# Projecting the keys third instead of fourth in an attention kernel whose projections run inside the attention of the step before

## The chip, the core and the metric

The kernel runs on one core of a Trainium2 chip. The core has TensorE (matrix products, called PE in the profile), VectorE (DVE), ScalarE (ACT), GpSimd (POOL) and SyncE (SP, which here issues the transfers). Each works through a queue of its own, and they meet at semaphores. The metric is the device time of one execution in microseconds (us). The kernel before took 1477.26 us, the median of three runs (1475.74 to 1477.37).

## The reference, cut to what matters

One transformer block in float32 on an input of 4 batches, 512 positions and 512 features: an adaptive layer norm, attention with 32 query heads and 8 key and value heads, and a second layer norm with a mixture of low-rank experts. The change touches the attention alone:

```python
q = (x @ wq).reshape(B, S, N_Q_HEADS, HEAD_DIM)      # 4 query heads for each key head
k = (x @ wk).reshape(B, S, N_KV_HEADS, HEAD_DIM)
v = (x @ wv).reshape(B, S, N_KV_HEADS, HEAD_DIM)
q, k = _rope(q, pos), _rope(k, pos)
...
scores = jnp.einsum('bqhgd,bshd->bhgqs', qg, k) * sm_scale
allowed = (j <= i) & (j > i - SLIDING_WINDOW)         # a window of 128 keys
...
attn = jax.nn.softmax(scores, axis=-1)
out = jnp.einsum('bhgqs,bshd->bqhgd', attn, v).reshape(B, S, N_Q_HEADS * HEAD_DIM)
return out @ wo
```

`_rope` turns the two halves of a head against each other: t1 cos - t2 sin beside t1 sin + t2 cos.

## The kernel before, in words

**Halves.** Every operand of a matrix product is held as a high half (a rounded copy, made by ScalarE) and a low half (what is left, made by GpSimd or VectorE). A product of two values is three matmuls: high by high, high by low, low by high.

**Steps and quarters.** There are 16 groups, one for each key head and pair of batches, and two steps in a group, one for each batch `b`. A step has four quarters `r`, one for each block of 128 queries. In a quarter TensorE does in this order (`group`, from line 574): the scores of the next block, a stretch of projection matmuls for the next step (`gap(2 * r)`), the product of probabilities and values (PV, lines 617 to 633), a second stretch (`gap(2 * r + 1)`), the turning of the next probabilities, and the output projection (line 647). So the projections of the next step, 6 x 12 matmuls in the order of `PROJ` and cut at `CUTS`, are spread over the attention of this one. In quarter 3 the next scores are already those of the next step: heads 0 to 2 before `gap(6)`, head 3 behind it (lines 608 to 615).

**The way of a slot.** Each query head or key head that was projected has a slot `i` from 0 to 4 in `PROJ` (V is slot 5 and isn't rotated). Its rotation goes round the engines: ScalarE copies its two halves of the rows crosswise into `swap` (`swap_halves`, lines 730 and 731), GpSimd multiplies `swap` by the sine (`rotate_sin`, line 1391; for slot 4 VectorE does it, line 1084), VectorE makes the cosine product into `rot` (`rotate_cos`, line 1041) and the sum (`rotate_sum`, line 1046), ScalarE casts the high half (`rope_to_hi`, line 735), and GpSimd subtracts it for the low half (`rope_lo`, line 1395; for slot 4 VectorE, `last_rope_lo`, line 1192). There are two `rot` and two `swap` buffers, used in turn: a slot's cosine product waits until the low half of the slot two before it is done (line 1040).

`DONE` says where: slot 0 late in quarter 0, slots 1 and 2 early and late in quarter 1, slots 3 and 4 early and late in quarter 2. Before, slot 2 is query head 2 and slot 3 is the key head. The queries have two buffers (`q2`), used by steps in turn; the keys have one (`kT`), which the current step reads for the last time in the scores at the start of quarter 2.

**The order on the other engines in quarter 2.** ScalarE: the four exponentials (`exps`), the swap of slot 3, the cast of the attention output (line 905), the swap of slot 4, the cast of slot 3, a cast of the probabilities (line 751), the cast of slot 4. VectorE: fold and maximum of the scores, an output addition, the probabilities, cosine product of slot 3, low half of the attention output (`output_lo`, line 1198), sum of slot 3, in some groups a product with gate rows (`gate_rows`, line 1104, in the groups `first0`, `first1` and `pre`), then cosine product, sine product and sum of slot 4, low half of the probabilities (line 1070), low half of slot 4. GpSimd: sine product of slot 3, low half of slot 3, two masked copies of the probabilities (`place_probs`, line 1402), and in steps with `b` = 0 the low half of a piece of weights.

**The waits of the first scores.** Each slot's halves are counted by two semaphores, `rope_hi` and `rope_done`, in the order of the slots. For the scores in quarter 3 TensorE waits for the high halves of slots 0 to 3 and the low halves of slots 0 to 2, does the two products of heads 0 and 2 that don't need K's low half, waits for that, and goes on; head 3 waits for slot 4's low half (lines 449 to 463):

```python
pe.wait_ge(rope_hi, s * 5 + 4)
pe.wait_ge(rope_done, s * 5 + 3)
for h in (0, 2):
    term(h, 0, 0, start=True)
    term(h, 1, 0)
pe.wait_ge(rope_done, s * 5 + 4)
for h in (0, 2):
    term(h, 0, 1, stop=True)
```

**Weights.** SyncE loads a group's weights while the group before runs; ScalarE and GpSimd split them in ten pieces (four of the output projection, six of Q, K and V, `split_pieces`), and TensorE waits for a count of pieces (`w_split`) at the head of each projection of the step `b` = 1.

## Time and profile before

| | |
|---|---|
| median of 3 runs | 1477.26 us (1475.74 to 1477.37) |
| profiled execution | 1474.42 us |
| its span, first to last instruction | 1472.7 us |
| mean granted TensorE clock | 0.997 |
| TensorE busy | 1431.1 us, 97% of the span |
| weight loads of TensorE | 1182.9 us, 80% |
| VectorE busy | 1054.6 us, 72% |
| ScalarE busy | 801.7 us, 54% |
| GpSimd busy | 740.3 us, 50% |

The profile is one execution; its rows give start and length of each instruction. In a timeline a row says start in us from the start of the span, length in us, engine, line of the kernel, operation, the tile that is written and those that are read, their shape, and how many instructions are drawn together; in brackets how long the engine stood idle before it and what ended that, where it did. PE rows are matmuls, PEld rows the loads of their weights. The ends of matmuls are modelled, so their starts are the better measure.

### The profile page before, as it was taken

To read this page: it belongs to the slowest core of one execution; us is meant where nothing else is said; L and a number is where in the kernel's file an instruction comes from. 1 tells how busy PE (TensorE), PEld (TensorE's weight loads), DVE (VectorE), ACT (ScalarE), POOL (GpSimd) and SP (SyncE) were. 2 spreads that over 40 slices of the span, in tenths; PEclk is the share of its full clock that TensorE was granted. 3 is DMA by queue.
4 is the path that set the end of the run, shared out by engine and by line. 5 is a ranking of instruction groups with operands and counts; after the bars stand their busy time and mean duration, and the time that the engine had idled before them with its cause. 6 is when DMAs were issued, how large, how long until landed. Compare 5 with 4: busy or idle time off the path is not lost.

```text
span 1472.7 us, 22421 instructions
## 1 busy us (share of the span) xinstructions
PE 1431.1 (97%) x7364; PEld 1182.9 (80%) x7364; DVE 1054.6 (72%) x1770; ACT 801.7 (54%) x2120; POOL 740.3 (50%) x646
## 2 busy tenths in 40 slices
PE   6899999999999999999999999999999999998998
PEld 4688888888888888878888888888888888877787
DVE  6787677677677777767777776777776777877764
ACT  3555555555555555566555555555555555555441
POOL 4555645555455645556554554545455554543021
PEclk9999999999999999999999999999999999999999
DMA  9401010101001010100201010100101010100011
GB/s 352 160 1 44 30 43 28 43 28 41 30 0 43 29 44 29 43 30 30 78 24 43 30 44 28 43 28 4 58 10 43 28 43 29 44 1 1 1 58 58
DMA packets 48751, 64.25 MB, mean 44 GB/s; under 512 B 5790, under 2 KB 22302, under 8 KB 48684
## 3 DMA queue, kind: packets, MB, share of 16 engines
q1 hardware_dynamic: 48684, 63.41, 13.2%
q8 instruction: 36, 0.59, 0.2%
q14 instruction: 31, 0.25, 0.1%
HBM read 59.21 MB, written 4.19 MB: 43 GB/s over the span
## 4 chain that ended last, share of the span: by engine, by line
PE 72%; DVE 9%; ACT 7%; POOL 6%; issue 5%; DMA 1%; SPq 0%; DVEq 0%; POOLq 0%; ACTq 0%
PE rings L437 27%; PE p_w L647 18%; PE p_s L444 11%; PE p_o L623 5%; PE p_o L632 3%; POOL kT_lo L1395 3%; PE p_t L475 3%; ACT p_s L744 2%; POOL swap L1391 2%; DVE p_s L1055 1%; DVE nmax L1057 1%; ACT swap L731 1%; ACT swap L730 1%; PE rings L588 1%; PE rings L569 1%
## 5 line engine op out<-in xcount | busy, mean ns | idle before, releaser
L437 PE MATMUL rings<-hT,wq_s_hi 128*128 128x512 f32 x1024 | 324.7, 394 | 2.3 <-DVE rot L1041 1.4
L1391 POOL TENSOR_TENSOR swap<-swap,tab 128x512 f32<-128x512 f32 x129 | 167.6, 1299 | 254.0 <-ACT swap L731 254.0
L744 ACT ACTIVATE p_s<-p_s,nmax 128x128 f32<-128x128 f32 x512 | 174.8, 342 | 166.8 <-DVE nmax L1057 166.8
L1046 DVE TENSOR_TENSOR rot<-rot,swap 128x512 f32<-128x512 f32 x160 | 180.7, 1129 | 62.0 <-POOL swap L1391 56.3
L437 PEld LDWEIGHTS rings<-hT,wq_s_hi 128*128 128x128 f32 x1024 | 188.5, 189 | 38.2 <-DVE rot L1041 1.8
L647 PE MATMUL p_w<-wo_s_hi,oT_hi 128*128 128x512 f32 x512 | 212.2, 415 | 4.2 <-DVE oT_lo L1198 2.4
L647 PE MATMUL p_w<-wo_s_hi,oT_lo 128*128 128x512 f32 x512 | 201.4, 393 | 0.0
L647 PE MATMUL p_w<-wo_s_lo,oT_hi 128*128 128x512 f32 x512 | 200.4, 391 | 0.0
L437 PE MATMUL rings<-hT,wq_s_lo 128*128 128x512 f32 x512 | 200.2, 391 | 0.0
L735 ACT CAST q_hi<-rot 128x512 fp32r<-128x512 f32 x128 | 79.6, 622 | 198.2 <-DVE rot L1046 197.5
L1041 DVE TENSOR_TENSOR rot<-rings,tab 128x512 f32<-128x512 f32 x160 | 110.5, 690 | 65.8 <-ACT swap L731 64.0
L1409 POOL TENSOR_TENSOR wo_s_lo<-wo_in,wo_s_hi 128x512 fp32r<-128x512 f32 x64 | 81.3, 1291 | 151.0 <-ACT wo_s_hi L738 150.9
L444 PE MATMUL p_s<-kT_hi,q_hi 128*128 128x256 f32 (+1 forms) x512 | 144.9, 286 | 1.8 <-POOL q_lo L1395 1.0
L444 PE MATMUL p_s<-kT_hi,q_lo 128*128 128x256 f32 (+1 forms) x512 | 142.7, 282 | 0.0
L444 PE MATMUL p_s<-kT_lo,q_hi 128*128 128x256 f32 (+1 forms) x512 | 138.7, 284 | 3.7 <-POOL kT_lo L1395 0.6
L1395 POOL TENSOR_TENSOR q_lo<-rot,q_hi 128x512 fp32r<-128x512 f32 x97 | 125.4, 1293 | 3.3 <-ACT q_hi L735 3.3
L730 ACT COPY swap<-rings 64x512 f32<-64x512 f32 x160 | 93.4, 584 | 59.3 <-PE rings L437 56.9
L647 PEld LDWEIGHTS p_w<-wo_s_hi,oT_hi 128*128 128x128 f32 x512 | 96.5, 189 | 36.2 <-issue 19.9
L905 ACT CAST oT_hi<-p_o 128x512 fp32r<-128x512 f32 x128 | 76.0, 594 | 79.1 <-PE p_o L632 77.6
L751 ACT CAST pT_hi<-p_t 128x512 fp32r<-128x512 f32 x128 | 74.8, 584 | 74.4 <-PE p_t L475 72.7
L647 PEld LDWEIGHTS p_w<-wo_s_hi,oT_lo 128*128 128x128 f32 x512 | 96.4, 188 | 22.2
L1409 POOL TENSOR_TENSOR wq_s_lo<-wq_in,wq_s_hi 128x512 fp32r<-128x512 f32 x64 | 82.2, 1307 | 63.2 <-ACT wq_s_hi L738 63.2
(226 smaller groups left out, 3226.8 us busy)
## 6 DMA issues: line engine op xcount, KB each, us to landing
wq_in<-in_L_attn_wq SPq DMA_DIRECT2D x16, 1024.0 KB, 5.5
wo_in<-in_L_attn_wo SPq DMA_DIRECT2D x16, 1024.0 KB, 5.2
acc<-in_L_attn_x SPq DMA_DIRECT2D x7, 1024.0 KB, 9.8
wm<-in_L_wmod SPq DMA_DIRECT2D x6, 1024.0 KB, 13.7
wk_in<-in_L_attn_wk SPq DMA_DIRECT2D x16, 256.0 KB, 5.8
wv_in<-in_L_attn_wv SPq DMA_DIRECT2D x16, 256.0 KB, 6.2
out<-rot SPq DMA_DIRECT2D x8, 256.0 KB, 2.0
out<-yo SPq DMA_DIRECT2D x8, 256.0 KB, 2.0
```

The lines of the kernel that those rows point to most:

```text
L437: mm = pe.matmul(dst[:, :], lhs, hT[b_next][rhs][:, k, :], start=(at == 0), stop=(at == MM - 1))
L444: return pe.matmul(p_s[:, h, 0:P if r == 0 else 2 * P], q2[parity][a][:, h, r * P:(r + 1) * P], kT[w][:, keys_before(r)], start=start, sto ...
L647: mm = pe.matmul(p_w[:, :], oT[a][:, h * P:(h + 1) * P], wo_s[w][:, h, :], start=(h == 0 and i == 0), stop=(h == GQ - 1 and i == 2))
L730: nc.scalar.copy(swap[par][0:64, :], src[64:128, :])
L735: nc.scalar.copy(dst, rot[par][:, :]).then_inc(rope_hi, 1)
L744: nc.scalar.activation(p_s[:, h, 0:P], p_s[:, h, 0:P], ACT.Exp, bias=nmax[:, h:h + 1], accum_out=rsum[:, h:h + 1]).then_inc(exped, 1)
L905: nc.scalar.copy(oT[0][:, :], p_o[:, :]).then_inc(o_hi, 1)
L1041: nc.vector.tensor_tensor(rot[par][:, :], src[:, :], cos, ALU.mult).then_inc(proj_freed, 1)
L1046: nc.vector.tensor_tensor(rot[par][:, :], rot[par][:, :], swap[par][:, :], ALU.add).then_inc(rope_sum, 1)
L1391: nc.gpsimd.tensor_tensor(swap[par][:, :], swap[par][:, :], sin, ALU.mult).then_inc(sin_done, 1)
L1395: nc.gpsimd.tensor_tensor(dst, rot[par][:, :], hi.bitcast(F32), ALU.subtract).then_inc(rope_done, 1)
L1409: nc.gpsimd.tensor_tensor(piece[0], piece[1], piece[2].bitcast(F32), ALU.subtract).then_inc(w_split, 1)
```

## The change

The order of the projections becomes Q0, Q1, K, Q2, Q3, V (`RING`, `PROJ`), so K is slot 2 and query head 2 is slot 3. The pieces of weights are split in the same order. Slot 2's rotation runs where it ran, late in quarter 1, but for K the high half is cast in quarter 2 behind the exponentials, and the low half subtracted in quarter 2 behind GpSimd's sine product of slot 3, since the current step reads `kT` until then. TensorE's first scores wait for slots 0 to 2 in full; heads 2 and 3 each wait for their own high half, do two products, and wait for their own low half.

```diff
@@ -46,9 +46,9 @@
 THETA = 10000.0
 
 
-RING = ["VT", "Q0", "Q1", "Q2", "K", "Q3", "V"]
+RING = ["VT", "Q0", "Q1", "K", "Q2", "Q3", "V"]
 RING_START = 2 * KT + 6
-PROJ = ["Q0", "Q1", "Q2", "K", "Q3", "V"]
+PROJ = ["Q0", "Q1", "K", "Q2", "Q3", "V"]
 ROTATED = [name for name in PROJ if name != "V"]
 
 DONE = {0: [[], [0]], 1: [[1], [2]], 2: [[3], [4]], 3: [[], []]}
@@ -58,8 +58,6 @@
 CUTS = [0, 9, 18, 28, 39, 51, 60, 65, 72]
 
 WO_PIECES, QKV_PIECES = GQ, GQ + 2
-NAMES = ["Q0", "Q1", "Q2", "Q3", "K", "V"]
-PIECE = {name: i for i, name in enumerate(NAMES)}
 PIECES = WO_PIECES + QKV_PIECES
 MOD2 = [3, 4, 2, 5]
 
@@ -279,7 +277,7 @@
 
         def q_or_k(half, parity, i):
 
-            return kT[half][:, :] if PROJ[i] == "K" else q2[parity][half][:, PIECE[PROJ[i]], :]
+            return kT[half][:, :] if PROJ[i] == "K" else q2[parity][half][:, int(PROJ[i][1]), :]
 
         def keys_before(r):
 
@@ -304,8 +302,8 @@
             wo_p = [(wo_s[half][:, h, :], wo_in[:, h, :], wo_s[0][:, h, :]) for h in range(GQ)]
             q_p = [(wq_s[half][:, :, h * HD:(h + 1) * HD], wq_in[:, :, h * HD:(h + 1) * HD],
                     wq_s[0][:, :, h * HD:(h + 1) * HD]) for h in range(GQ)]
-            kv_p = [(w[half][:, :, :], w_in[:, :, :], w[0][:, :, :]) for w, w_in in ((wk_s, wk_in), (wv_s, wv_in))]
-            return wo_p, q_p + kv_p
+            k_p, v_p = [(w[half][:, :, :], w_in[:, :, :], w[0][:, :, :]) for w, w_in in ((wk_s, wk_in), (wv_s, wv_in))]
+            return wo_p, q_p[0:2] + [k_p] + q_p[2:4] + [v_p]
 
 
         QKV_AFTER = {(0, 2): [0], (0, 3): [1, 2, 3], (1, 0): [4, 5]}
@@ -426,11 +424,11 @@
                     if at == 0:
                         pe.wait_ge(proj_freed, n - 1)
                         if pieces is not None:
-                            pe.wait_ge(w_split, pieces + (PIECE[PROJ[i]] + 1))
+                            pe.wait_ge(w_split, pieces + (i + 1))
                     if PROJ[i] in ("K", "V"):
                         lhs = (wk_s if PROJ[i] == "K" else wv_s)[w][:, k, :]
                     else:
-                        h = PIECE[PROJ[i]]
+                        h = int(PROJ[i][1])
                         lhs = wq_s[w][:, k, h * HD:(h + 1) * HD]
                     if rows is not None and i == 0 and term == 1:
                         pe.wait_ge(h_done, rows + (k + 1))
@@ -448,20 +446,16 @@
                         pe.wait_ge(probs_ready, k)
                         if r == 0:
 
-                            pe.wait_ge(rope_hi, s * 5 + 4)
+                            pe.wait_ge(rope_hi, s * 5 + 3)
                             pe.wait_ge(rope_done, s * 5 + 3)
-                            for h in (0, 2):
-                                term(h, 0, 0, start=True)
-                                term(h, 1, 0)
-                            pe.wait_ge(rope_done, s * 5 + 4)
-                            for h in (0, 2):
-                                term(h, 0, 1, stop=True)
-                            heads = [h for h in heads if h not in (0, 2)]
                     for h in heads:
-                        if r == 0 and h == GQ - 1:
-                            pe.wait_ge(rope_done, s * 5 + 5)
+                        late = r == 0 and h >= 2
+                        if late:
+                            pe.wait_ge(rope_hi, s * 5 + (h + 2))
                         term(h, 0, 0, start=True)
                         term(h, 0, 1)
+                        if late:
+                            pe.wait_ge(rope_done, s * 5 + (h + 2))
                         mm = term(h, 1, 0, stop=True)
                     if heads[-1] == GQ - 1:
                         mm.then_inc(scores_ready, 1)
@@ -755,7 +749,7 @@
                     for i in QKV_AFTER.get((b, r), []) if not last else []:
                         act.wait_ge(wqkv_loaded, G * 48 + 96)
 
-                        act.wait_ge(proj_ready, ring_at(G, 0, NAMES[i]) + 1)
+                        act.wait_ge(proj_ready, ring_at(G, 0, PROJ[i]) + 1)
                         weight_hi(qkv_hi[i])
 
                 def spare_out(name):
@@ -886,6 +880,10 @@
                                     weight_hi(piece)
                             if r < QB - 1:
                                 exps(k + 1)
+                            if r == 2 and not idle:
+                                i = PROJ.index("K")
+                                act.wait_ge(scores_ready, k + 2)
+                                rope_to_hi(rope_at(G, b, i), (1 + b + i) % 2, q_or_k(0, 1 - b, i))
                             if r == 0:
                                 act.wait_ge(vd_ready, step(G, b) + 1)
                                 nc.scalar.copy(vd[0][:, :, :], v_diff[:, :, :]).then_inc(vd_hi, 1)
@@ -919,7 +917,8 @@
                             if not (idle and r == QB - 1):
                                 probs_hi(k + 1)
                             for i in blocks[r][1]:
-                                rope_to_hi(rope_at(G, b, i), (1 + b + i) % 2, q_or_k(0, 1 - b, i))
+                                if PROJ[i] != "K":
+                                    rope_to_hi(rope_at(G, b, i), (1 + b + i) % 2, q_or_k(0, 1 - b, i))
                             if r < QB - 1:
                                 next_weights(G, b, r, last)
                             if kind == "ln":
@@ -1435,9 +1434,12 @@
                             for i in blocks[r][0] + blocks[r][1]:
                                 if i != SIN_ON_DVE:
                                     rotate_sin(rope_at(G, b, i), (1 + b + i) % 2)
+                            if r == 2 and not idle:
+                                i = PROJ.index("K")
+                                rope_lo(rope_at(G, b, i), (1 + b + i) % 2, q_or_k(1, 1 - b, i), q_or_k(0, 1 - b, i))
                             for part in (0, 1):
                                 for i in blocks[r][part]:
-                                    if i != SIN_ON_DVE:
+                                    if i != SIN_ON_DVE and PROJ[i] != "K":
                                         rope_lo(rope_at(G, b, i), (1 + b + i) % 2, q_or_k(1, 1 - b, i), q_or_k(0, 1 - b, i))
                                 if part == 0 and r < QB - 1 and not idle:
                                     place_probs(slot(G, b, r + 1))
```

## Rows read from the trace of the kernel before

**Rows 1.** The page's first part: busy time, share of span, instructions.

```profile
PE 1431.1 (97%) x7364; PEld 1182.9 (80%) x7364; DVE 1054.6 (72%) x1770; ACT 801.7 (54%) x2120; POOL 740.3 (50%) x646
```

**Rows 2.** Line 444, the scores: idle time before them until what (us, times).

```profile
  DVE q_lo L1192: 13.0, 32
  POOL kT_lo L1395: 8.2, 32
```

**Rows 3.** Timeline of TensorE, 300 to 392 us.

```profile
334.97 0.48 PE L647 MATMUL p_w<-wo_s_hi,oT_hi 128*128 128x512 f32 x1
...
337.82 0.22 PE L444 MATMUL p_s<-kT_hi,q_hi 128*128 128x128 f32 x1
...
338.11 0.27 PE L444 MATMUL p_s<-kT_hi,q_lo 128*128 128x128 f32 x1
338.51 0.44 PE L444 MATMUL p_s<-kT_lo,q_hi 128*128 128x128 f32 x2
...
339.12 0.69 PE L437 MATMUL rings<-hT,wv_s_hi 128*128 128x512 f32 x2
...
340.44 0.33 PE L444 MATMUL p_s<-kT_hi,q_hi 128*128 128x128 f32 x1
340.60 0.28 PE L444 MATMUL p_s<-kT_lo,q_hi 128*128 128x128 f32 x1
...
340.82 0.45 PE L623 MATMUL p_o<-pT_hi,v_hi 128*128 128x512 f32 x1
```

**Rows 4.** Chain of waits, 600 to 700 us: start, length, what.

```profile
672.57 0.95 PE p_s L444 x9
```

**Rows 5.** Timeline of GpSimd, 312 to 355 us.

```profile
325.81 1.29 POOL L1395 TENSOR_TENSOR q_lo<-rot,q_hi 128x512 fp32r<-128x512 f32 x1
...
333.01 1.29 POOL L1391 TENSOR_TENSOR swap<-swap,tab 128x512 f32<-128x512 f32 x1 [2.70 <-ACT swap L731]
336.71 1.74 POOL L1395 TENSOR_TENSOR kT_lo<-rot,kT_hi 128x512 fp32r<-128x512 f32 x1 [2.41 <-ACT kT_hi L735]
```

**Rows 6.** Timeline of VectorE, 312 to 355 us.

```profile
325.98 1.67 DVE L1046 TENSOR_TENSOR rot<-rot,swap 128x512 f32<-128x512 f32 x1 [0.77 <-POOL swap L1391]
...
333.58 0.69 DVE L1198 TENSOR_TENSOR oT_lo<-p_o,oT_hi 128x512 fp32r<-128x512 f32 x1
334.43 0.69 DVE L1046 TENSOR_TENSOR rot<-rot,swap 128x512 f32<-128x512 f32 x1 [0.15 <-POOL swap L1391]
336.02 0.69 DVE L1041 TENSOR_TENSOR rot<-rings,tab 128x512 f32<-128x512 f32 x1 [0.90 <-ACT swap L731]
336.63 0.68 DVE L1084 TENSOR_TENSOR swap<-swap,tab 128x512 f32<-128x512 f32 x1
337.43 1.57 DVE L1046 TENSOR_TENSOR rot<-rot,swap 128x512 f32<-128x512 f32 x1
...
339.69 0.69 DVE L1192 TENSOR_TENSOR q_lo<-rot,q_hi 128x512 fp32r<-128x512 f32 x1
```

**Rows 7.** Tile kT_lo, K's low half: shortest, median, longest in ns.

```profile
L1395 POOL TENSOR_TENSOR kT_lo<-rot,kT_hi x32: 1297/1741/1817, 45.4 to 1337.5; 128x512 fp32r<-128x512 f32 x32
```

**Rows 8.** Timeline of ScalarE, 312 to 355 us.

```profile
331.52 0.21 ACT L744 ACTIVATION_READ_ACCUMULATOR p_s<-p_s,nmax 128x1 f32 x1
331.76 0.58 ACT L730 COPY swap<-rings 64x512 f32<-64x512 f32 x1
...
334.81 0.58 ACT L730 COPY swap<-rings 64x512 f32<-64x512 f32 x1 [1.26 <-PE rings L437]
...
336.01 0.62 ACT L735 CAST kT_hi<-rot 128x512 fp32r<-128x512 f32 x1
336.54 0.58 ACT L751 CAST pT_hi<-p_t 128x512 fp32r<-128x512 f32 x1
```

**Rows 9.** Timeline of VectorE, 72 to 90 us, a step with gate rows.

```profile
87.50 0.69 DVE L1104 TENSOR_TENSOR acc<-p_t,acc 128x512 f32<-128x512 f32 x1
88.56 0.69 DVE L1041 TENSOR_TENSOR rot<-rings,tab 128x512 f32<-128x512 f32 x1 [0.37 <-ACT swap L731]
```

## The prediction

> **What bounds the kernel.** I read the page first, then who TensorE waits for, then the timelines of one ordinary step. TensorE is busy for 97% of the span, the next engine, VectorE, for 72% [rows 1]: only time that TensorE stands still, or work taken from it, can move the end, and the change leaves the 7364 matmuls as they are. So I looked for its pauses in the lines that the change touches. Ahead of the score matmuls it, or its weight loader, stood idle until K's low half came (8.2 us over 32 times) and until Q3's low half came (13.0 us over 32 times; a part of that is the loader's ordinary spacing) [rows 2]. That is about all that this change can win.
>
> One step, between 331 and 341 us, shows these pauses. The nine score matmuls of heads 0 to 2 begin at 337.82, three more follow in 0.29 us, then nothing until 338.51, and the projections go on at 339.12 [rows 3]: 1.30 us for nine matmuls. Where TensorE comes late enough, the same nine take 0.95 [rows 4], so the pause costs 0.35. It ends with K's low half on GpSimd: 336.71 plus 1.74 is 338.45, then 0.06 to the matmul [rows 5]. Head 3 begins at 340.44, 0.06 after the end of Q3's low half on VectorE (339.69 plus 0.69 is 340.38) [rows 3, 6]; that pause is some 0.1. The 32 low halves of K have a median of 1.741 us [rows 7]; 28 of the 31 steps that score for the next one repeat all these distances within 0.05 us, in two more TensorE comes 0.4 later, and the very last has other work between.
>
> **The chain behind the two halves.** ScalarE ends the exponentials at 331.73 and at once copies the slot's swapped halves at 331.76 [rows 8]: ScalarE, not the projection, sets this start. GpSimd multiplies by the sine at 333.01 to 334.30 [rows 5], VectorE adds at 334.43 to 335.12 [rows 6]. Then 0.90 us of room: the next cosine product starts at 336.02, for it waits for the swap of Q3 (334.81 to 335.99), and the high half of this slot is cast at 336.01, behind that same swap [rows 6, 8]. From there: sine product on VectorE at 336.63, GpSimd's low half 336.71 to 338.45, VectorE's second sum 337.43 to 339.00, Q3's low half 339.69 to 340.38.
>
> **How the two engines hold each other up.** A sum on VectorE takes 0.69 us alone (334.43), but 1.67 when GpSimd has begun a low half 0.17 earlier: that half runs 325.81 to 327.10, the sum ends at 327.65, 0.55 later [rows 5, 6]. The other way round, the low half takes 1.74 instead of 1.29 when VectorE's sine product began 0.08 before it, and ends 1.14 after that product's end (337.31 to 338.45) [rows 5, 6]. I use these three distances. The Trainium skill, page "SBUF — State Buffer", section "Who interferes with whom", says that a VectorE instruction with two SBUF inputs and a GpSimd instruction that reads SBUF exclude each other, whichever starts first for its whole length. The trace agrees on who is held up, but the held one ends 0.55 after the release, not a whole 0.69; by a full 0.69 the sum below would be some 0.14 us a step larger, an estimate.
>
> **The change, part by part.**
> *Projection order and weights.* The same 72 projection matmuls in the same stretches; K takes the time of Q2 and Q2 that of K. Pieces of weights are split in the order in which they are used: same number, same engines; no DMA is added or moved, SyncE's waits count the same totals. K's pieces are ready earlier and TensorE never waits for a piece in an ordinary step. 0.
> *K's cast and subtraction, moved from one quarter into the next.* K is now rotated in the late part of quarter 1, where Q2 was, so one cast and one low half leave the end of that quarter (0.6 us of ScalarE, 1.29 of GpSimd). Both engines idle there, nothing is won. They come back in quarter 2, because the old keys are still read: the cast behind the exponentials and ahead of the swap, the subtraction behind the sine product.
>  - ScalarE: a cast keeps the next instruction off for 0.53 us (336.01 to 336.54) [rows 8]. Queued behind it are the swap, now 332.29 instead of 331.76, and the cast of the attention output. The sine product ends at 334.83 instead of 334.30.
>  - VectorE's low half of the attention output moves with them from 333.58–334.27 to about 334.80; the output projection that needs it starts at 334.97 [rows 3, 6]. It fits by 0.17; if it did not, 0.1 us a step. I take 0.
>  - GpSimd goes straight into K's low half, 334.79 to 336.08, since that waits for nothing. VectorE's sum comes 0.17 behind it, as at 325.98, and ends at 336.63 instead of 335.12: 0.53 for the cast, 0.98 for the hold. Room was 0.90, one start overlaps the end before by 0.07: the cosine product starts at 336.56, 0.54 late.
>  - Behind it all is 0.54 late: sine product 337.17 to 337.85, Q2's low half (which takes the place of K's) ends 1.14 later at 338.99, second sum 339.54, Q3's low half 340.92.
>  - GpSimd's two masked copies for quarter 3's PV stand behind Q2's low half and come as late as it; PV, which needs them, moves 0.32 of these 0.54 itself, so at most 0.22 a step could be lost there. The first of them is wanted only by PV's fourth matmul; I take 0.
> *TensorE's waits.* Heads 0 and 1 run through at 337.82, K being long done, and head 2's third matmul could start near 338.66. It waits for 338.99 plus 0.06, and 0.16 later (the distance from a waiting matmul to the next, 340.44 to 340.60 [rows 3]) the projections go on at 339.21; before it was 339.12. So the pause has got another name and the 0.35 is not won. Head 3 may now do two of its matmuls before it needs Q3's low half: PV starts at 340.92 + 0.06 + 0.16 = 341.14. Before it was 340.82 [rows 3]. That is +0.32 a step. In general: PV moves by the lateness of Q3's low half less 0.22. Bounds: −0.22 (not late at all) and +0.46 (0.69 instead of 0.55 after the release). I take +0.30, the sum above nearly as it comes.
> *Six steps with gate rows.* In two steps each of three groups VectorE has another 0.69 between first sum and cosine product, and only 0.37 of room is left [rows 9]. There the cosine product gets some 1.07 late, Q2's low half starts ahead of the sine product, and the hold goes the other way twice: Q3's low half up to 1.2 late, PV up to +0.97. Lower bound as in other steps, +0.30; I take the middle, +0.65.
> *Start and end.* The first scores, ahead of the loop, also wait for Q3 last: −0.2 to 0, once; last step 0.
>
> **Sum.** 24 x 0.30 + 6 x 0.65 − 0.2 = 7.2 + 3.9 − 0.2 = +10.9 us. The profiled execution took 1474.42 us (1472.7 of span and 1.7 around it), so it would take 1485.3; the three runs have a median of 1477.26, 2.8 above, and by that 1488.2. I say 1488.
>
> **Rivals.**
> 1. *Faster: Q3's low half isn't late.* One mechanism: K's low half fits into GpSimd's idle 2.4 us without holding VectorE's sum, or the cast costs ScalarE nothing. For it: GpSimd idles from 334.3 to 336.7, the sum has 0.90 of room, and either delay alone (0.53 or 0.98) about fits. Against: both come on the same sum, and the very same pair at 325.8 shows the hold. It decides from a lateness under 0.22 us; with none, head 2 waits no more, PV comes at 340.38 + 0.06 + 0.16 = 340.60, −0.22 a step: 30 x −0.22 = −6.6, 1470.7 us. Chance 0.20.
> 2. *No change.* Lateness of 0.15 to 0.3, for instance because the cast starts while the last exponential's sum is read out: within 3 us (0.2%, about what a measurement of this kernel can tell from no change) of 1477.3. Chance 0.13.
> 3. *Slower still.* The attention output's low half misses its 0.17 of room and the gate steps go to their upper bound: 24 x 0.42 + 6 x 1.07 = 16.5, 1494 us, more if the sum comes ahead of K's low half and pushes it. For it: the room is thin; against: each wait ends at most 0.06 after its releaser in these rows. Chance 0.10.
>
> Forecast, +4 to +16 us: 0.57. By sign: faster 0.20, same 0.13, slower 0.67. The likeliest case alone lies within 1481 to 1493; to leave out no more than 2 in 10 the range reaches down over no change into the upper edge of rival 1, 1473, and up to 1495.
>
> **What would show it.** In the changed kernel's timeline of an ordinary step: a cast of K between the last exponential and the swap; K's low half directly behind the sine product with VectorE's sum of about 1.7 us beside it; TensorE's pause before head 2's last matmul with Q2's low half as its end; a pause inside head 3 of about 0.5; a period about 0.3 us longer. Wrong if Q3's low half ends no later against the start of the scores than the 2.56 us of before (337.82 to 340.38): then rival 1 holds. If the pauses are as said but quarter 2's output projection starts later, rival 3.

## The result, and the profile after

The changed kernel takes 1488.79 us (median of 6 runs, 1487.86 to 1490.95), the kernel before on the same chip 1477.32 (6 runs, 1474.42 to 1478.69): a ratio of 1.0093, interval 1.0080 to 1.0105, 11.5 us slower. 1488 had been said, within 1473 to 1495.

The page of the profiled execution after (1490.94 us, clock 0.995), its span, the first part as in [rows 1], and from the fourth part the shares of the chain that ended last:

```profile
span 1489.2 us, 22452 instructions
...
PE 1435.5 (96%) x7364; PEld 1188.6 (80%) x7364; DVE 1082.6 (73%) x1770; ACT 797.6 (54%) x2120; POOL 733.2 (49%) x646
...
PE 60%; DVE 18%; ACT 11%; POOL 5%; issue 4%; DMA 1%; DVEq 0%; ACTq 0%; SPq 0%
```

The chain of the kernel before:

```profile
PE 72%; DVE 9%; ACT 7%; POOL 6%; issue 5%; DMA 1%; SPq 0%; DVEq 0%; POOLq 0%; ACTq 0%
```

Each of these engines executes as many instructions as before. VectorE is busy for 28 us more: nobody gave it work, it was held. Nearly all of it lies in the sums of the rotation, 160 in both kernels, which by the page's rows took 180.7 us before and take 208.2 now. In the chain TensorE's share falls from 72% to 60%, VectorE's doubles from 9% to 18% and ScalarE's goes from 7% to 11%: more often than before these two set the pace.

Who the scores (now line 442) wait for, the answer to [rows 2]:

```profile
  DVE q_lo L1191: 18.3, 62
  POOL q_lo L1394: 13.1, 46
  ACT q_hi L729: 12.3, 14
```

K's low half is gone from the list, as the change has it. In its place stands Q2's low half on GpSimd with 13.1 us where K's had 8.2; Q3's low half grew from 13.0 to 18.3, and there is a new entry, a query head's high half. (The counts are of TensorE and of its weight loader together, as before.)

One ordinary step shows how. TensorE, 340 to 344 us (compare [rows 3]):

```profile
340.58 0.22 PE L442 MATMUL p_s<-kT_hi,q_hi 128*128 128x128 f32 x1
...
341.76 0.33 PE L442 MATMUL p_s<-kT_hi,q_lo 128*128 128x128 f32 x1 [0.18 <-POOL q_lo L1394]
341.92 0.67 PE L435 MATMUL rings<-hT,wv_s_hi 128*128 128x512 f32 x2
...
343.13 0.22 PE L442 MATMUL p_s<-kT_hi,q_hi 128*128 128x128 f32 x1
343.19 0.27 PE L442 MATMUL p_s<-kT_lo,q_hi 128*128 128x128 f32 x1
343.69 0.33 PE L442 MATMUL p_s<-kT_hi,q_lo 128*128 128x128 f32 x1 [0.23 <-DVE q_lo L1191]
343.85 0.44 PE L617 MATMUL p_o<-pT_hi,v_hi 128*128 128x512 f32 x1
```

The nine scores now take 341.92 - 340.58 = 1.34 us (1.30 before). Head 3 does two matmuls and stands still until 343.69. PV comes 343.85 - 340.58 = 3.27 after the first score, 3.00 before.

The three engines behind it, 334 to 344 us. ScalarE (compare [rows 8]):

```profile
334.37 0.63 ACT L729 CAST kT_hi<-rot 128x512 fp32r<-128x512 f32 x1
335.02 0.58 ACT L724 COPY swap<-rings 64x512 f32<-64x512 f32 x1
```

GpSimd ([rows 5]):

```profile
336.28 1.30 POOL L1390 TENSOR_TENSOR swap<-swap,tab 128x512 f32<-128x512 f32 x1 [4.48 <-ACT swap L725]
337.53 1.29 POOL L1394 TENSOR_TENSOR kT_lo<-rot,kT_hi 128x512 fp32r<-128x512 f32 x1
340.10 1.60 POOL L1394 TENSOR_TENSOR q_lo<-rot,q_hi 128x512 fp32r<-128x512 f32 x1 [1.28 <-ACT q_hi L729]
```

VectorE ([rows 6]):

```profile
337.70 1.67 DVE L1045 TENSOR_TENSOR rot<-rot,swap 128x512 f32<-128x512 f32 x1 [0.17 <-POOL swap L1390]
339.29 0.68 DVE L1040 TENSOR_TENSOR rot<-rings,tab 128x512 f32<-128x512 f32 x1
...
342.94 0.69 DVE L1191 TENSOR_TENSOR q_lo<-rot,q_hi 128x512 fp32r<-128x512 f32 x1
```

Read it in the order of time: the cast of K stands ahead of the swap; GpSimd goes from the sine straight into K's low half at 337.53; VectorE's sum starts 0.17 behind that and takes 1.67 instead of 0.69; the cosine product, which had 0.90 of idle time ahead of it, has none; Q3's low half ends at 343.63, 3.05 after the first score (2.56 before).

A step with gate rows ([rows 9]; here the one from 72 to 94 us), VectorE:

```profile
88.64 0.68 DVE L1103 TENSOR_TENSOR acc<-p_t,acc 128x512 f32<-128x512 f32 x1
89.25 0.68 DVE L1040 TENSOR_TENSOR rot<-rings,tab 128x512 f32<-128x512 f32 x1
89.84 1.44 DVE L1083 TENSOR_TENSOR swap<-swap,tab 128x512 f32<-128x512 f32 x1
...
93.01 0.69 DVE L1191 TENSOR_TENSOR q_lo<-rot,q_hi 128x512 fp32r<-128x512 f32 x1
```

GpSimd in it:

```profile
89.45 1.28 POOL L1394 TENSOR_TENSOR q_lo<-rot,q_hi 128x512 fp32r<-128x512 f32 x1 [1.28 <-ACT q_hi L729]
```

Here the cosine product comes so late that GpSimd's Q2 low half (89.45) starts ahead of the sine product, which then takes 1.44 instead of 0.68.

Where the time of the two profiled executions went, from the spacing of the steps (a step counts from the start of its first work on TensorE, the turning of V):

| | said | measured |
|---|---|---|
| 24 ordinary steps | 24 x 0.30 = 7.2 | 7.9 (18 of them 0.27 to 0.34, mean 0.30; six in groups 5 to 7, some with layer-norm work beside them, 0.23 to 0.76) |
| 6 steps with gate rows | 6 x 0.65 = 3.9 | 5.9 (0.96 to 1.03) |
| start | -0.2 | -0.5 |
| last step and end | 0 | 2.24 + 0.9 |
| sum | 10.9 | 16.5 |

These 16.5 are more than the 11.5 of the medians, for the profiled execution of before was the shortest of its six and that of after all but the longest. Three of the other five runs of after have spans of about 1486.2 at clock 0.997, 13.5 above the 1472.7 of before at the same clock; the other two have 1487.8 at 0.996 and 1489.2 at 0.995, the last as in the profiled execution. A part of what the last step costs is told by the clock. Two stretches of the last step after (the stretch, its length; busy time of PE, PEld, DVE, ACT, POOL with instructions; granted clock; DMA share; GB/s):

```profile
1330.00:1335.00 5.00, 2.83 (x14) 2.18 (x13) 3.23 (x8) 2.91 (x11) 0.10 (x1) 0.94 0.00 2
1335.00:1340.00 5.00, 5.00 (x19) 3.97 (x19) 1.99 (x3) 2.57 (x6) 1.84 (x2) 0.72 0.00 0
```

The same stretches of the changed kernel with another cut (the cut at 67, among the experiments below), which has the same rotation and comes to this step 0.8 us later:

```profile
1330.00:1335.00 5.00, 2.83 (x13) 2.02 (x13) 3.74 (x8) 2.13 (x10) 0.91 (x1) 1.00 0.01 2
1335.00:1340.00 5.00, 5.00 (x27) 4.19 (x28) 2.54 (x5) 4.17 (x8) 2.64 (x3) 1.00 0.00 0
```

TensorE is busy for 2.83 us of the first stretch in both; in one the granted clock then is 0.72 (between the two levels of 1.2 and 2.4 GHz, so a part of the stretch ran at the lower one) and it does 19 matmuls, in the other 27. The step costs +2.24 in the one and +0.68 in the other: some 1.6 us of it went with the lower clock. Whether the change makes such a drop likelier is open. Of the seven traces here in which the sum is held, four show the drop in this step, which costs them 1.65 to 2.60, and three don't (0.36 to 0.68); of the seven in which it isn't held, the kernel before among them, none shows it.

### The profile page after: what moved, and what is told of

It reads as the page before. It is cut to its first block, busy times and chain, and to the rows that moved or that the text cites. A ratio compares the mean times of both kernels' runs of the same rounds, so it can differ in the third digit from the quotient of the medians.

```text
span 1489.2 us, 22452 instructions
## 1 busy us (share of the span) xinstructions
PE 1435.5 (96%) x7364; PEld 1188.6 (80%) x7364; DVE 1082.6 (73%) x1770; ACT 797.6 (54%) x2120; POOL 733.2 (49%) x646
## 4 chain that ended last, share of the span: by engine, by line
PE 60%; DVE 18%; ACT 11%; POOL 5%; issue 4%; DMA 1%; DVEq 0%; ACTq 0%; SPq 0%
PE rings L435 20%; PE p_w L641 17%; PE p_s L442 9%; DVE rot L1045 4%; PE p_o L617 4%; ACT p_s L738 3%; POOL swap L1390 3%; PE p_o L626 3%; PE p_t L469 3%; DVE nmax L1056 2%; DVE p_s L1054 2%; DVE rot L1040 2%; DVE swap L1083 2%; POOL kT_lo L1394 2%; DVE q_lo L1191 1%
## 5 line engine op out<-in xcount | busy, mean ns | idle before, releaser
L1045 DVE TENSOR_TENSOR rot<-rot,swap 128x512 f32<-128x512 f32 x160 | 208.2, 1301 | 62.1 <-POOL swap L1390 56.5
L442 PE MATMUL p_s<-kT_hi,q_lo 128*128 128x256 f32 (+1 forms) x512 | 147.2, 288 | 11.8 <-DVE q_lo L1191 6.9
L1394 POOL TENSOR_TENSOR q_lo<-rot,q_hi 128x512 fp32r<-128x512 f32 x97 | 133.3, 1374 | 43.1 <-ACT q_hi L729 43.1
L442 PE MATMUL p_s<-kT_lo,q_hi 128*128 128x256 f32 (+1 forms) x512 | 143.8, 281 | 0.0
L435 PEld LDWEIGHTS rings<-hT,wq_s_lo 128*128 128x128 f32 x512 | 96.9, 189 | 21.4
```

Of the source, the lines that this page charges most:

```text
L435: mm = pe.matmul(dst[:, :], lhs, hT[b_next][rhs][:, k, :], start=(at == 0), stop=(at == MM - 1))
L442: return pe.matmul(p_s[:, h, 0:P if r == 0 else 2 * P], q2[parity][a][:, h, r * P:(r + 1) * P], kT[w][:, keys_before(r)], start=start, sto ...
L1045: nc.vector.tensor_tensor(rot[par][:, :], rot[par][:, :], swap[par][:, :], ALU.add).then_inc(rope_sum, 1)
L1394: nc.gpsimd.tensor_tensor(dst, rot[par][:, :], hi.bitcast(F32), ALU.subtract).then_inc(rope_done, 1)
```

## The experiments

All were timed beside the kernel before; a ratio is to that kernel. "Step" is the mean spacing of the 18 ordinary steps outside groups 5 to 7, less that of before. In the expectations, theory A is that of the prediction. Its rivals: the hold alone does it, the order of TensorE's waits does it, the cast alone does it. The first step with gate rows lies at the start, where the granted clock differs between executions (0.83 to 1.00 from 60 to 70 us; 0.97 in the kernel before); it scatters from -1.79 to +1.53 and is left out where the text says so.

**K's cast behind the swap of slot 3: the cast's delay taken away, the hold left.**

```diff
-    if r == 2 and not idle:
-        i = PROJ.index("K")
-        act.wait_ge(scores_ready, k + 2)
-        rope_to_hi(...)
     ...
     for i in blocks[r][0]:
         swap_halves(...)
+    if r == 2 and not idle:
+        i = PROJ.index("K")
+        act.wait_ge(scores_ready, k + 2)
+        rope_to_hi(...)
```

> Change: in quarter 2 ScalarE casts K's high half behind the swap of slot 3 instead of ahead of it; all else as in the changed kernel. Theory A (two delays, K's cast ahead of the swap, 0.53 us, and K's low half holding VectorE's sum, 0.98 us, lie on the same sum, which has 0.90 us of room, so Q3's low half is 0.5 us late): with the cast gone from the path 0.98 against 0.90 is left, Q3's low half is at most 0.1 late, PV in quarter 3 comes 0.1 to 0.2 us sooner than before the change, the six steps with gate rows stay some 0.3 us slower; 1472 to 1476 us. Rival B (the hold of VectorE by K's low half decides alone, the cast is hidden): no more than 2 us from the changed kernel, 1486 to 1490. Rival C (TensorE's new wait order costs, whatever the other engines do): 1486 to 1490.

Measured: 1475.4 us, ratio 0.9993 (0.9983 to 1.0002). Step -0.21; steps with gate rows +0.50. VectorE:

```profile
335.46 1.40 DVE L1045 TENSOR_TENSOR rot<-rot,swap 128x512 f32<-128x512 f32 x1
336.79 0.68 DVE L1040 TENSOR_TENSOR rot<-rings,tab 128x512 f32<-128x512 f32 x1
```

The sum is still held: it takes 1.40 and ends 1.80 after the end of the sine product (335.06), as in the changed kernel (1.79), so the whole hold is there. No harm comes of it in an ordinary step: the hold alone fits into the room of 0.90, with the usual overlap of 0.07, but not into the 0.37 of a step with gate rows. The time is that of before, because the 24 gains and the 6 losses about cancel: 24 x -0.21 + 6 x 0.50 = -2.0.

**K's low half ahead of the sine: the hold taken away, the cast left.**

```diff
+    if r == 2 and not idle:
+        i = PROJ.index("K")
+        rope_lo(...)
     for i in blocks[r][0] + blocks[r][1]:
         if i != SIN_ON_DVE:
             rotate_sin(...)
-    if r == 2 and not idle:
-        i = PROJ.index("K")
-        rope_lo(...)
```

> Change: in quarter 2 GpSimd subtracts K's low half ahead of the sine product of slot 3 instead of behind it; K's cast stays between the exponentials and the swap. Theory A: VectorE's sum of slot 3 takes 0.69 us again and is late by the 0.5 of the cast alone, within its room of 0.90; Q3's low half is not late, PV 0.2 us a step sooner than before the change, in the steps with gate rows (room 0.37) some 0.1 less; 1470 to 1473 us. Rival B (the hold alone): the same as theory A, 1470 to 1473. Rival D (the cast alone decides): 1486 to 1490. Rival C (wait order of TensorE): 1486 to 1490.

Measured: 1470.74 us, ratio 0.9964 (0.9951 to 0.9977). Step -0.21; steps with gate rows about -0.1 but for the first. GpSimd:

```profile
332.46 1.29 POOL L1394 TENSOR_TENSOR kT_lo<-rot,kT_hi 128x512 fp32r<-128x512 f32 x1 [3.30 <-ACT kT_hi L729]
333.70 1.31 POOL L1390 TENSOR_TENSOR swap<-swap,tab 128x512 f32<-128x512 f32 x1
```

VectorE:

```profile
335.13 0.69 DVE L1045 TENSOR_TENSOR rot<-rot,swap 128x512 f32<-128x512 f32 x1 [0.21 <-POOL swap L1390]
336.15 0.69 DVE L1040 TENSOR_TENSOR rot<-rings,tab 128x512 f32<-128x512 f32 x1 [0.33 <-ACT swap L725]
```

K's low half is over when the sine begins, and the sum behind the sine is 0.69 again. The cast alone fits too: 0.33 of the room of 0.90 is left. If the hold alone did it, the run before this would have stayed slow; if the cast alone, this one; if the order of TensorE's waits, both. What remains is the theory that both delays are needed.

**Both ahead: that, and K's cast ahead of the exponentials.**

```diff
+    if r == 2 and not idle:
+        i = PROJ.index("K")
+        act.wait_ge(scores_ready, k + 2)
+        rope_to_hi(...)
     if r < QB - 1:
         exps(k + 1)
-    (the same four lines, here)
```

> Change: in quarter 2 K's cast goes ahead of the exponentials, where ScalarE stood idle for 1.9 us, and K's low half ahead of GpSimd's sine product, where it stood idle for 2.7 us. Theory A: neither delay is left, PV 0.22 us a step sooner than before the change in all 30 steps, 6.6 us: 1469 to 1472 us, the fastest of the four. Rival C (wait order of TensorE): 1486 to 1490. Rival E (the exponentials become late by the cast): slower than the kernel with the half alone moved, 1474 or more.

Measured: 1469.14 us, ratio 0.9954 (0.9940 to 0.9968). Step -0.22, steps with gate rows -0.17 to -0.22 but for the first. VectorE:

```profile
333.61 0.69 DVE L1045 TENSOR_TENSOR rot<-rot,swap 128x512 f32<-128x512 f32 x1 [0.16 <-POOL swap L1390]
335.20 0.69 DVE L1040 TENSOR_TENSOR rot<-rings,tab 128x512 f32<-128x512 f32 x1 [0.90 <-ACT swap L725]
```

TensorE:

```profile
336.97 0.22 PE L442 MATMUL p_s<-kT_hi,q_hi 128*128 128x128 f32 x1
...
337.92 0.67 PE L435 MATMUL rings<-hT,wv_s_hi 128*128 128x512 f32 x2
...
339.62 0.33 PE L442 MATMUL p_s<-kT_hi,q_lo 128*128 128x128 f32 x1 [0.16 <-DVE q_lo L1191]
339.78 0.45 PE L617 MATMUL p_o<-pT_hi,v_hi 128*128 128x512 f32 x1
```

The room of 0.90 is back. The nine scores run through in 0.95 (336.97 to 337.92), so the pause ahead of head 2 is gone, and head 3 still waits for Q3's low half. PV comes 2.81 after the first score, 0.19 earlier than before; rival 1 of the prediction had 0.22. So the new order of projections was not at fault: with the two additions placed elsewhere it wins 7 us. Cast and hold cost something only where their sum overflows the room; a 2 x 2 of them (step): neither -0.22, cast -0.21, hold -0.21, both +0.30.

**TensorE's two waits of a late head put together.**

```diff
     if late:
-        pe.wait_ge(rope_hi, s * 5 + (h + 2))
+        pe.wait_ge(rope_done, s * 5 + (h + 2))
     term(h, 0, 0, start=True)
     term(h, 0, 1)
-    if late:
-        pe.wait_ge(rope_done, s * 5 + (h + 2))
     mm = term(h, 1, 0, stop=True)
```

> Change: heads 2 and 3 wait for their whole low half ahead of their first matmul, as head 3 did before the change, instead of ahead of their third; all else as in the changed kernel. Theory A: PV follows the end of Q3's low half by 0.44 us instead of 0.22, so every step is 0.2 us longer than in the changed kernel: 1493 to 1496 us. Rival C' (the split of the waits does nothing or costs): 1486 to 1489.

Measured: 1497.05 us, ratio 1.0149 (1.0130 to 1.0168). Step +0.49, steps with gate rows +1.20 to +1.28 but for the first. This is above the 1493 to 1496 expected. TensorE:

```profile
344.33 0.33 PE L442 MATMUL p_s<-kT_hi,q_hi 128*128 128x128 f32 x1 [0.18 <-DVE q_lo L1189]
...
344.71 0.45 PE L615 MATMUL p_o<-pT_hi,v_hi 128*128 128x512 f32 x1
```

Three matmuls now follow the wait instead of one, and PV starts 0.38 after the first of them instead of 0.16. The split of the waits is worth the difference, 0.2 a step (the prediction's 0.22): it made the loss smaller and is not its cause.

**The product with gate rows behind slot 4's rotation, in quarter 2.**

```diff
-    if first:
+    if first and r != 2:
         gate_rows(...)
-    if kind == "pre":
+    if kind == "pre" and r != 2:
         gate_rows(...)
     ...
     for i in blocks[r][1]:
         rotate(G, b, i)
+    (both, for r == 2)
```

> Change: as the changed kernel, but in quarter 2 the product with gate rows goes behind slot 4's rotation on VectorE instead of between the sum of slot 3 and the cosine product of slot 4. Theory A (in these six steps the room is 0.37 instead of 0.90 us because of this product): the six steps fall from 0.96 to 1.03 us over the kernel before to the 0.30 of the ordinary ones, some 4 us in all: 1483 to 1486 us. Rival F (these steps are slow for another reason, as their output additions and transfers): no more than 1 us from the changed kernel, 1487 to 1490.

Measured: 1489.53 us, ratio 1.0095 (1.0080 to 1.0111): no gain that shows, where theory A had some 4 us. The time came out in the range of rival F. The steps with gate rows fell only from +0.99 to +0.67. VectorE in one of them:

```profile
90.22 1.65 DVE L1045 TENSOR_TENSOR rot<-rot,swap 128x512 f32<-128x512 f32 x1
91.79 0.68 DVE L1103 TENSOR_TENSOR acc<-p_t,acc 128x512 f32<-128x512 f32 x1
...
92.99 0.68 DVE L1191 TENSOR_TENSOR q_lo<-rot,q_hi 128x512 fp32r<-128x512 f32 x1
```

The product left the place ahead of the cosine and took one ahead of Q3's low half, on the same chain. So it was put behind that as well.

**The same product behind Q3's low half** (the lines for r == 2 stand behind `last_rope_lo(G, b)`).

```diff
     if SIN_ON_DVE in blocks[r][1]:
         last_rope_lo(G, b)
+    (both calls of gate_rows, for r == 2)
```

> Change: as the changed kernel, but in quarter 2 the product with gate rows goes behind Q3's low half on VectorE. With the product between slot 4's sum and Q3's low half, the six steps only fell from 1.0 to 0.7 us over the kernel before. Theory A (0.69 of VectorE ahead of Q3's low half, wherever it stands there, is what these steps lose more than the ordinary ones): they fall to 0.3 us, some 4 us less than the changed kernel in the trace; 1483 to 1487 us. Rival F (something else in these steps): they stay at 0.7 or more.

Measured: 1488.62 us, ratio 1.0078 (1.0059 to 1.0096), outside the 1483 to 1487 of theory A. The steps with gate rows were +0.36, +0.31, +0.31 in three of the six, as ordinary ones; the first, at the start, +1.27 at a lower clock (0.83); the two of group 14 stayed at +0.84 and +0.79, and why is open. Three steps of 0.66 less are 2 us of 1488, and the interval overlaps that of the change: in the trace the product's place explains what is above +0.30 in three steps, in the time it can't be told.

**Where the pause inside head 3 goes: cuts.** In all of these Q3's low half is the last wait of a step. One or two projection matmuls moved from behind PV to before head 3 can cover it.

```diff
-CUTS = [0, 9, 18, 28, 39, 51, 60, 65, 72]
+CUTS = [0, 9, 18, 28, 39, 51, 60, 67, 72]      (66 in the first)
```

Both ahead with 66:

> Change: the kernel with K's cast and low half both ahead, and one projection matmul of V more in the stretch ahead of head 3 in quarter 3 (cut at 66 instead of 65). Theory A (the only pause left at the scores is that inside head 3, 339.29 to 339.62 in its trace, until Q3's low half is there): a matmul of 0.23 us fills it; 0.2 us a step, 5 to 7 us less than with 65: 1462 to 1465 us. Rival G (Q3's low half is paced by TensorE, or the softmax behind head 3 becomes late by as much): 1468 to 1471.

Both ahead with 67:

> Change: as the kernel with the cut at 66, with the cut at 67. Theory A: the pause left of 0.1 us goes too and the refill behind it, 1 to 4 us less than with 66: 1459 to 1464 us. Rival G: head 3 comes later than its halves by 0.1, the softmax behind it is late, no better than with 66 or up to 3 us worse.

The changed kernel with 67:

> Change: the changed kernel with the cut at 67: two matmuls of V, 0.46 us, go into the pause inside head 3 and the stretch behind PV is as much shorter. Theory A (the whole loss of the ordinary step is this pause, grown by 0.5 from Q3's low half, and the one inside head 2 is as long as the one before it): 0.35 to 0.45 us a step back, 1475 to 1479 us, about the kernel before. Rival C (wait order of TensorE) or F (the loss sits elsewhere in the step): 1486 to 1490.

Measured: 1468.26 (ratio 0.9953, 0.9940 to 0.9967), 1471.23 (0.9974, 0.9964 to 0.9984) and 1489.96 us (1.0099, 1.0083 to 1.0114). The steps: -0.23, -0.11, +0.33. Theory A missed in all three, by 3 to 11 us, and each came out as its rival said: the pause inside head 3 is gone in each (all but 0.06 of it with 66), and nothing is won. The last of the three, TensorE:

```profile
344.54 0.28 PE L442 MATMUL p_s<-kT_lo,q_hi 128*128 128x128 f32 x1
344.65 0.27 PE L442 MATMUL p_s<-kT_hi,q_lo 128*128 128x128 f32 x1
...
347.90 0.47 PE L641 MATMUL p_w<-wo_s_hi,oT_hi 128*128 128x512 f32 x1 [0.42 <-DVE oT_lo L1197]
```

The two scores run through, and the pause stands ahead of the output projection: it starts 0.58 us later than 0.23, the spacing of the projection matmuls, after the last of them (347.09) would have it; with cut 66 that is 0.32, with 65 it is 0.11. From the end of PV a chain runs over ScalarE's cast of the output (346.44) and VectorE's low half of it (347.06 to 347.75) to that matmul; the seven projection matmuls behind PV cover it at 65 and five don't. PV itself starts 3.31 after the first score (344.76 less 341.45; 3.27 at 65), since Q3's low half comes no sooner. So with this order of the output projection it is the time of PV that counts, and a cut alone can't buy what PV loses.

**The output projection's eight matmuls of the high half first**, for that chain's last member is the low half.

```diff
-pe.wait_ge(o_done, k + 1)
+pe.wait_ge(o_hi, k + 1)
 for h in range(GQ):
     ...
-    for i, (a, w) in enumerate([(0, 0), (0, 1), (1, 0)]):
-        mm = pe.matmul(p_w, oT[a] of h, wo_s[w] of h, ...)
+    for w in (0, 1):
+        mm = pe.matmul(p_w, oT[0] of h, wo_s[w] of h, ...)
+pe.wait_ge(o_done, k + 1)
+for h in range(GQ):
+    mm = pe.matmul(p_w, oT[1] of h, wo_s[0] of h, ...)
```

On the changed kernel with cut 67:

> Change: the changed kernel with the cut at 67, and the output projection does its eight matmuls of the high half first, behind a wait for that half alone, and waits for the low half ahead of the last four. Theory H (with the cut at 67 the pause inside head 3 was gone and came back as a pause of 0.58 us ahead of quarter 3's output projection, which waits for the attention output's low half on VectorE): this pause goes, and those of 0.1 to 0.4 us ahead of quarter 0's output projection with it, 0.5 to 0.8 us a step: 1465 to 1474 us. Rival I (the time only moves on to the next wait, that for the probabilities or for the scores): 1485 to 1490.

On both ahead with 67:

> Change: the kernel with K's cast and low half both ahead, the cut at 67, and the output projection with its high half first. Theory H: neither the pauses at the scores nor that ahead of the output projection are left, 0.6 to 0.9 us a step less than the kernel before: 1449 to 1460 us. Rival I: 1466 to 1472.

On both ahead with 65:

> Change: the kernel with K's cast and low half both ahead, the cut at 65, and the output projection with its high half first. Theory H: the pause of 0.33 us inside head 3 stays, the small ones ahead of the output projections (0.1 in quarter 3, 0.1 to 0.4 in quarter 0) go: 0.2 to 0.4 us a step less than without it, 1456 to 1464 us. Rival I: 1467 to 1471.

Measured: 1470.76 (ratio 0.9964, 0.9949 to 0.9978), 1454.95 (0.9855, 0.9838 to 0.9872) and 1464.87 us (0.9921, 0.9905 to 0.9938): the first two as expected, the third 1 us above its range. With the second cover the first one works. On both ahead, cut 67 wins nothing without this edit (ratio 0.9954 with 65, 0.9974 with 67; the step goes from -0.22 to -0.11) and 10 us with it (1464.87 to 1454.95). The middle one is faster than both kernels, by 22 us against before. Its page:

```profile
PE 1410.7 (97%) x7364; PEld 1182.0 (82%) x7364; DVE 1056.3 (73%) x1770; ACT 800.5 (55%) x2120; POOL 740.3 (51%) x646
```

TensorE in a quarter 0 of it:

```profile
309.68 0.40 PE L641 MATMUL p_w<-wo_s_lo,oT_hi 128*128 128x512 f32 x1
310.59 0.50 PE L641 MATMUL p_w<-wo_s_hi,oT_hi 128*128 128x512 f32 x1 [0.52 <-POOL wo_s_lo L1412]
```

The last row is what is late next: in the first quarter of steps `b` = 0 the output projection now reaches a piece of its weights before GpSimd has split it. The matmul comes 0.91 after the one before it where the spacing is 0.23, and these steps win 0.64 less than the others (-0.39 against -1.03). An earlier split was not tried.

## Why the prediction was right, and where it was off

- *TensorE's pauses bound the kernel; nothing for order, weights and transfers.* It holds: the same matmuls, and in the ordinary step shown none waits for a piece.
- *The cast, 0.53.* The sine began 1.28 after the end of the exponentials (331.73 to 333.01) and begins 1.79 after it now (334.49 to 336.28): 0.51.
- *The hold, 0.98.* From the end of the sine to the end of the sum: 0.82 before, 1.79 now (337.58 to 339.37): 0.97. The held sum ends 0.55 after the half that holds it (338.82), as in [rows 5, 6]. The prediction cites the Trainium skill ("SBUF — State Buffer", "Who interferes with whom") for the rule that whoever starts first excludes the other. The trace agrees on the order: K's low half starts first and the sum takes 1.67 in an ordinary step, Q2's low half starts first and the sine product takes 1.44 in a step with gate rows. It doesn't agree with a wait of the whole length: the sine product too ends 0.55 after the half (90.73 to 91.28), where it takes 0.68 alone. The measurement decides, and the prediction's sum used it.
- *Room 0.90, everything behind it 0.54 late.* Against the first score the cosine product is 0.51 late (1.80 before it, now 1.29), Q3's low half 0.49. The 2 x 2 above shows that each delay by itself fits the room, so the overflow is the cause and not merely a sum that agrees.
- *Low half of the output fits by 0.17; masked copies 0.* It ends at 337.53, the output projection starts at 337.72; the distance from the turning to that start is 0.35 as before. PV's six matmuls run through.
- *Q2's low half takes the place of K's.* Yes; the nine scores take 1.34 instead of 1.30 (+0.09 had been said), while K's went from the list of waits.
- *PV +0.32 after the first score, taken +0.30 a step.* +0.27 in the step shown, and +0.30 as the mean of 18 steps. The larger sum of 0.14 a step by a whole 0.69 after the release didn't come.
- *Six steps with gate rows.* Here a term was mis-sized: I took the middle of the bounds, +0.65, and the steps cost 0.99, the upper one (0.97). I had worked out the chain that leads there, and the trace of the step above shows it: against the first score (89.92) the cosine product is 1.13 late (1.07 said), Q3's low half 1.23 (1.2 said). No row spoke for a half of it. That is 6 x 0.34 = 2 us short.
- *Last step 0, start -0.2 to 0.* The last step costs 0.68 in the trace with cut 67, where the clock stays up. The start came out at -0.46, with the clock at 1.00 in both kernels up to about 56 us; in the traces of the twelve experiments the same stretch lies between -0.66 and +0.99, so it tells nothing of the -0.2. Neither was worked out from rows.
- *The bridge to the median.* With the last step at full clock the sum by rows is 7.9 + 5.9 - 0.5 + 0.7 = 14.0, without the 0.9 of the end, whose cause is open (both ahead, which is faster than before, has 1.1 there); I had 10.9. What made 1488 come within 1 us of 1488.79 is also that the 2.8 us which I added for the runs of before weren't there after: the profiled execution of before is the shortest in a scatter of 4 us, and four of the six runs of after lie within 1.7 us of each other, at clocks of 0.996 and 0.997 where it had 0.997. So the mechanism and the ordinary step were right, the gate steps too small, and the closeness of the total is partly luck, two misses of opposite sign.
- *Rivals.* Rival 1 named what happens where Q3's low half isn't late, and both ahead reached it: PV -0.19 and the step -0.22, with -0.22 said. It held also for the two delays taken singly, where that half ends 2.55 and 2.59 after the first score (2.56 before). In the ordinary steps of all runs that half is either at most 0.05 late or some 0.5, so that 0.22 is the point which decides is not shown.

## What to carry to other kernels

Where a step of work is moved onto two engines that feed the same instruction, add both delays ahead of the first instruction that both reach and compare with the idle time before the next one there: each may fit alone and the two not, and then it is enough to move one of them away. A pause that is covered by work taken from behind a second wait comes back at that wait, so look for what is late next on both sides before moving a cut, and let the operand that comes last be used last. Where a chain has been worked out to one end of a range and no row speaks against it, take that end, not the middle.

## What the runs showed of the hardware

In the last step, with TensorE busy for 2.83 of 5 us in both, the granted clock fell to 0.94 and 0.72 in the changed kernel's profiled execution and stayed at 1.00 in another kernel with the same rotation; the step took 1.6 us more. The ends of two profiled executions compare no better than that.

GpSimd's masked copy, which has one tile to read, is held as well. GpSimd before, 328 to 340 us:

```profile
328.42 0.64 POOL L1402 TENSOR_SCALAR_AFFINE_SELECT pT_lo<-pT_lo 128x512 fp32r<-128x512 f32 x1 [0.27 <-DVE pT_lo L1070]
...
338.41 1.09 POOL L1402 TENSOR_SCALAR_AFFINE_SELECT pT_hi<-pT_hi 128x512 fp32r<-128x512 f32 x1
```

The first took 0.64; the second began while VectorE's second sum of [rows 6] ran (to 339.00) and ended 0.50 after it. A matmul behind a wait is followed by the next 0.16 later, where unhindered ones of 128 columns follow each other by 0.11: with three matmuls behind one wait, what follows them starts 0.38 after the first.
